# A down quarter inside its own up projection, padded bias rows, and an earlier setup

## The edit

The rows of b2, the ones that multiply them, and the rows of ln_b and their weights become 128 partitions deep, with zeros beyond the true rows. w1 and w2 get semaphores of their own, and the gates, the w2 mean, the low part of w1 and the centring of w2 (in four pieces) move to the front; the b2 work and the gated layer-norm products move behind `take_h2T` of the first step. The first down quarter of a step runs between experts six, seven and eight of its own up projection in every step, as only the last step had it; the second quarter runs at the start of the next body. `mask_q` moves ahead of `scale(f, 1)`, the exponential of the gate behind the first attention exponential, and the fillers that keep TensorE busy at the start are set anew. Cut to its core, eight columns of indent taken off:

```diff
@@ -76,7 +76,7 @@
...
 b2_mean = sb("b2_mean", [EXPERTS, 1])
-b2_rows = sb("b2_rows", [2, EXPERTS, D], f32r)
+b2_rows = sb("b2_rows", [P, EXPERTS, D], f32r)
 b2_high = sb("b2_high", [EXPERTS, D], f32r)
...
@@ -84,11 +84,11 @@
...
 mask16 = sb("mask16", [P, 2, KEYS], bf16)
-ones = sb("ones", [2, P])
+ones = sb("ones", [P, P])
 one = sb("one", [P, 1])
...
 table = sb("table", [P, 1])
-ones_r = sb("ones_r", [2, P], f32r)
+ones_r = sb("ones_r", [P, P], f32r)
 mhalf = sb("mhalf", [P, 8])
...
@@ -99,7 +99,7 @@
...
 ln_gG = sb("ln_gG", [P, BATCH, EXPERTS, D])
-ln_bG = sb("ln_bG", [EXPERTS, BATCH, D])
+ln_bG = sb("ln_bG", [P, BATCH, D])
...
@@ -134,7 +134,7 @@
...
 wexp = sb("wexp", [P, TILES, EXPERTS])
-wexpT = sb("wexpT", [EXPERTS, STEP])
+wexpT = sb("wexpT", [P, STEP])
 hid = sb("hid", [P, EXPERTS, CH, STEP])
...
@@ -156,7 +156,9 @@
...
 loaded_ffn, loaded_f, loaded_rest = sem("loaded_ffn"), sem("loaded_f"), sem("loaded_rest")
+loaded_w1, loaded_w2 = sem("loaded_w1"), sem("loaded_w2")
 b2_moved = sem("b2_moved")
+ones_s, pad_s = sem("ones_s"), sem("pad_s")
 set_pool, set_act, set_pe = sem("set_pool"), sem("set_act"), sem("set_pe")
...
@@ -218,7 +220,7 @@
...
-F_LOADS = [(w1, "w1"), (w2, "w2"), (b2, "b2"), (ln_b, "ln_b")]
+F_LOADS = [(b2, "b2"), (ln_b, "ln_b")]
 ALL_F = 16 * (len(F_LOADS) + 1)
...
@@ -239,12 +241,15 @@
...
     load_pack("ffn", loaded_ffn)
+    sp.dma_start(whole(w1), t["w1"]).then_inc(loaded_w1, 16)
+    sp.dma_start(whole(w2), t["w2"]).then_inc(loaded_w2, 16)
     for dst, name in F_LOADS:
...
     sp.wait_ge(set_b2, 1)
+    sp.wait_ge(pad_s, 1)
     for row, part_of_b2 in enumerate((b2_high, b2_low)):
...
@@ -261,11 +266,17 @@
...
     g.memset(one[:, :], 1.0)
-    g.memset(ones[:, :], 1.0)
+    g.memset(ones[:, :], 0.0).then_inc(ones_s, 1)
+    pool.wait_ge(ones_s, 1)
+    g.memset(ones[0:2, :], 1.0)
     g.memset(hT[:, :, 0:BLK], 0.0)
...
     pool.wait_ge(set_pool, 2)
+    g.memset(b2_rows[:, :, :].bitcast(fp32), 0.0)
+    g.memset(ln_bG[:, :, :], 0.0)
+    g.memset(wexpT[:, :], 0.0).then_inc(pad_s, 1)
+    pool.wait_ge(pad_s, 1)
     for half in range(2):
...
@@ -331,52 +342,56 @@
     def low_w1(h):
...
             pool.wait_ge(w1_hi_s, 1)
-        ee = slice(h * HALF, (h + 1) * HALF)
+        ee = slice(h * HALF // 2, (h + 1) * HALF // 2)
         g.tensor_tensor(w1_lo[:, ee, :, :], w1[:, ee, :, :], w1_hi[:, ee, :, :].bitcast(fp32),
...
     def set_w2():
...
         pool.wait_ge(w2_mean_s, 1)
-        g.tensor_tensor(w2[:, :, :], w2[:, :, :], bc(w2_mean[:, :], 2, D), ALU.subtract).then_inc(w2_s, 1)
+        for q in range(4):
+            rows = slice(q * EXPERTS * CH // 4, (q + 1) * EXPERTS * CH // 4)
+            g.tensor_tensor(w2[:, rows, :], w2[:, rows, :], bc(w2_mean[:, rows], 2, D),
+                            ALU.subtract).then_inc(w2_s, 1)
     def gated_ln(b):
...
             pool.wait_ge(gates_s, 1)
+            pool.wait_ge(loaded_f, ALL_F)
         g.tensor_tensor(ln_gG[:, b, :, :], ln_g[:, :, :], bc(gates[:, b, 1, :], 1, EXPERTS), ALU.mult)
-        g.tensor_tensor(ln_bG[:, b, :], ln_b[:, :], gates[0:EXPERTS, b, 1, :], ALU.mult).then_inc(lng_s, 1)
+        g.tensor_tensor(ln_bG[0:EXPERTS, b, :], ln_b[:, :], gates[0:EXPERTS, b, 1, :], ALU.mult).then_inc(lng_s, 1)
     def front(n):
         rstd_front(n)
+        rstd_front(n + 1)
+        for h in range(4):
+            low_w1(h)
+        set_w2()
     def body(i, att, ffn, nxt):
         n, f = i + 1, i - 1
-        if nxt:
+        if nxt and i > 0:
             rstd_front(n)
...
             coefficients(f, 0)
-        if i == 0:
-            low_w1(0)
         if ffn:
...
         if i == 0:
-            set_w2()
             add_b_o(0)
-            low_w1(1)
         if nxt:
...
             add_experts(f, 0)
-        if i == 1:
-            gated_ln(1)
         if att:
...
         if i == 0:
+            pool.wait_ge(h2_s, 1)
             gated_ln(0)
+            gated_ln(1)
         if ffn:
...
@@ -478,26 +493,26 @@
...
         a.activation(center_r[:, :], center[:, :], ACT.Copy)
-        act.wait_ge(loaded_f, ALL_F)
+        act.wait_ge(loaded_w1, 16)
         a.activation(w1_hi[:, :, :, :], w1[:, :, :, :], ACT.Copy).then_inc(w1_hi_s, 1)
...
     def body(i, att, ffn, nxt):
         n, f = i + 1, i - 1
-        if ffn:
+        if i == STEPS:
             exp_weight(f)
-        if i == STEPS:
             square_sum(f, 0)
...
             exp(i, 0)
+        if ffn and att:
+            exp_weight(f)
+            square(f, 0)
+        if att:
             exp(i, 1)
...
             exp(i, 2)
-        if ffn and att:
-            square(f, 0)
-        if att:
             take_probT(i, 1)
...
@@ -612,7 +627,9 @@
...
             dve.wait_ge(lnb_done, f)
-        v.tensor_copy(wexpT[:, :], U[1][0:EXPERTS, 0:STEP]).then_inc(wT_out, 1)
+        if f == 0:
+            dve.wait_ge(pad_s, 1)
+        v.tensor_copy(wexpT[0:EXPERTS, :], U[1][0:EXPERTS, 0:STEP]).then_inc(wT_out, 1)
     def add_ln_b(f):
...
@@ -742,10 +759,14 @@
...
-    def gated_out():
+    def gated_w_o():
...
         v.tensor_tensor(w_oG[:, :, :], bc(w_o[:, :], 1, BATCH), gates[:, :, 0, :], ALU.mult)
+
+    def gated_b_o():
+
+        dve.wait_ge(bias_o_s, 1)
         v.tensor_tensor(b_oG[:, :, :], bc(b_o[:, :], 1, BATCH), gates[:, :, 0, :], ALU.mult).then_inc(b_o_s, 1)
...
     def sum_b_o():
@@ -763,20 +784,25 @@
...
     def set_w2_mean():
+        dve.wait_ge(loaded_w2, 16)
         pre.link(v.reduce_sum(w2_mean[:, :], w2[:, :, :], axis=AX))
...
     def front(n):
...
         set_gates_abs()
+        set_gates()
         dve.wait_ge(loaded_att, 16)
+        gated_w_o()
         mask_q(n)
         sum_b_o()
+        gated_b_o()
         stats_front(n + 1)
...
         shift(n, 3)
+        set_w2_mean()
     def body(i, att, ffn, nxt):
...
@@ -786,26 +812,22 @@
...
             normed_front(n)
-        if i == 0:
-            set_gates()
         if ffn and att:
...
             zsum(f, 1)
-        if i == 0:
-            set_ffn_bias()
-            set_w2_mean()
-            gated_out()
-        if ffn and att:
-            scale(f, 1)
         if nxt:
             mask_q(n)
+        if ffn and att:
+            scale(f, 1)
         if att:
...
             take_h2T(i)
+        if i == 0:
+            set_ffn_bias()
         if ffn and att:
...
@@ -909,7 +931,7 @@
     def up(i, e):
...
             if i == 0:
-                pe.wait_ge(w1_lo_s, 2)
+                pe.wait_ge(w1_lo_s, 4)
             pe.wait_ge(h2_s, i + 1)
...
@@ -985,7 +1007,7 @@
...
     def down_start(f, q):
         if f == 0 and q == 0:
-            pe.wait_ge(w2_s, 1)
+            pe.wait_ge(w2_s, 4)
             pe.wait_ge(b2_moved, 32)
...
@@ -1048,27 +1070,26 @@
...
     def front(n):
         turn_x(n)
-        keep_warm(6)
+        keep_warm(3)
         proj_k(n)
...
         bias_of_v()
-        keep_warm(6)
+        keep_warm(2)
         pe.wait_ge(mask_s, 1)
...
     def body(i, att, ffn, nxt):
...
         if ffn and att:
-            down(f, 0, 0)
+            down(f, 1, 0)
+            down(f, 1, 1)
         if i == 0:
-            keep_warm(5)
+            keep_warm(8)
         if att:
             turn(i, 0)
-        if ffn and att:
-            down(f, 0, 1)
         if i == 0:
...
@@ -1084,10 +1105,6 @@
...
             keep_warm_last(2)
-        if ffn and att:
-            down(f, 1, 0)
-        if i == 0:
-            keep_warm(1)
         if att:
...
@@ -1096,14 +1113,12 @@
...
             values(i, 1)
-        if ffn and att:
-            down(f, 1, 1)
-        if att:
             turn(i, 3)
-            values(i, 2)
         if nxt:
...
             proj_q(n)
+        if att:
+            values(i, 2)
         if ffn and att:
...
@@ -1135,13 +1154,9 @@
...
             up(i, 5)
-        if i == STEPS - 1:
             down(i, 0, 0)
-        if att:
             up(i, 6)
-        if i == STEPS - 1:
             down(i, 0, 1)
-        if att:
             up(i, 7)
...
```

More of the change, by code:

```diff
@@ L794, in body @@
                     zsum(f, 1)
-                if i == 0:
-                    set_ffn_bias()
-                    set_w2_mean()
-                    gated_out()
+                if nxt:
+                    mask_q(n)
                 if ffn and att:
                     scale(f, 1)
-                if nxt:
-                    mask_q(n)
                 if att:
```

## What the kernel has to compute

```python
mod = (silu(c) @ wmod).reshape(2, 6, 1, -1)
sa, ca, ga, sb, cb, gb = (mod[:, k] for k in range(6))
ga = sign(ga) * maximum(abs(ga), 0.25); gb = sign(gb) * maximum(abs(gb), 0.25)
h = layernorm(x) * (1 + ca) + sa
x = x + ga * windowed_attention(h)            # causal, the last 32 keys
h = layernorm(x) * (1 + cb) + sb
ew, ei = top_k(h @ gate_w, 2); ew = softmax(ew)
for each expert e:
    o = gelu(h @ w1[e] + b1[e]) @ w2[e] + b2[e]
    y[e] = layernorm(h + o) * ln_g[e] + ln_b[e]
x = x + gb * sum over e of wE[e] * y[e]       # wE is zero outside the top two
```

## The kernel as it stood

| what | before |
|---|---|
| median of 3 runs | 299.12 us (298.89 to 300.03) |
| the profiled execution's own time | 298.0 us |
| its span in the profile | 296.0 us |
| busy PE / DVE / ACT / POOL | 251.6 / 186.1 / 158.0 / 134.3 us |
| granted TensorE clock, mean of the span | 0.952 of full speed |
| the same at 20 to 30, 30 to 38, 38 to 46 us | 0.74, 0.63, 0.50 |
| the same from 54 to 281 us | 1.00 |
| chain that ended last: PE, DVE, ACT, POOL | 46%, 22%, 16%, 10% of the span |

### Its profile

The page is one execution under the profiler, slowest core; times in us unless marked ns, Lnnn a source line. Parts: engine busy times, 40 slices in busy tenths (PEclk is TensorE's granted clock), DMA queues, the critical chain, the costliest instruction groups (busy, mean ns, idle before and its releaser), DMA issues.

```text
span 296.0 us, 7767 instructions
## 1 busy us (share of the span) xinstructions
PE 251.6 (85%) x3058; PEld 203.0 (69%) x3058; DVE 186.1 (63%) x570; ACT 158.0 (53%) x419; POOL 134.3 (45%) x245
## 2 busy tenths in 40 slices
PE   7949149898998989898989899898989898999980
PEld 3627149686876868686878687777868686777860
DVE  2599856446594668637874668465954686455065
ACT  2354304854387356935585538635783659336650
POOL 5132741028752457045722665255613570268066
PEclk9977656999999999999999999999999999999996
DMA  7910000000000000000000000000000000000000
GB/s 214 364 57 3 1 2 0 0 3 2 2 19 3 2 2 7 14 2 0 3 18 2 2 2 18 3 4 2 18 2 2 0 3 18 3 2 0 20 0 18
DMA packets 5651, 6.22 MB, mean 21 GB/s; under 512 B 336, under 2 KB 5104, under 8 KB 5360
## 3 DMA queue, kind: packets, MB, share of 16 engines
q1 hardware_dynamic: 5616, 5.74, 5.9%
HBM read 4.68 MB, written 1.05 MB: 19 GB/s over the span
## 4 chain that ended last, share of the span: by engine, by line
PE 46%; DVE 22%; ACT 16%; POOL 10%; issue 5%; DMA 1%; POOLq 0%; ACTq 0%; DVEq 0%
ACT hid L469 9%; PE z L980 9%; PE turns L843 5%; PE score L944 5%; DVE q_st L573 4%; PE score L952 4%; DVE xn L553 3%; PE turns L845 3%; ACT L447 3%; PE turns L844 3%; POOL zrstd L299 3%; DVE ypart L641 2%; POOL rstd L329 2%; PE score L1024 2%; PE score L963 2%
## 5 line engine op out<-in xcount | busy, mean ns | idle before, releaser
L469 ACT ACTIVATE hid<-turns,pack_ffn 128x256 f32<-128x256 f32 x128 | 50.5, 473 | 46.4 <-PE turns L845 46.4
L980 PE MATMUL z<-w,hid 128*128 128x128 f32 x480 | 66.6, 284 | 0.0
L980 PEld LDWEIGHTS z<-w,hid 128*128 128x128 f32 x480 | 57.5, 191 | 8.6 <-issue 8.3
L298 POOL TENSOR_SCALAR zvar<-zss 128x4 f32<-128x4 f32 x32 | 8.7, 273 | 92.1 <-DVE zss L627 81.5
L843 PE MATMUL turns<-h_hi,w_hi 128*128 128x256 f32 x128 | 40.3, 315 | 5.0 <-ACT hid L469 4.8
L312 POOL TENSOR_TENSOR ypart<-ypart 128x256 f32<-128x256 f32 (+1 forms) x60 | 36.0, 600 | 15.5 <-DVE ypart L641 12.5
L641 DVE SCALAR_TENSOR_TENSOR ypart<-z,zcoef,ln_gG 128x128 f32<-128x128 f32 x120 | 34.1, 340 | 11.8 <-POOL zcoef L303 11.8
L844 PE MATMUL turns<-h_lo,w_hi 128*128 128x256 f32 x128 | 36.5, 285 | 0.0
L845 PE MATMUL turns<-h_hi,w_lo 128*128 128x256 f32 x128 | 36.5, 285 | 0.0
L299 POOL TENSOR_TENSOR zrstd<-zvar,mhalf 128x4 f32<-128x4 f32 x32 | 32.3, 1008 | 2.7
L843 PEld LDWEIGHTS turns<-h_hi,w_hi 128*128 128x128 f32 x128 | 24.7, 193 | 9.8 <-ACT hid L469 9.5
(11 more groups left out here) (138 smaller groups left out, 459.6 us busy)
## 6 DMA issues: line engine op xcount, KB each, us to landing
w<-in_w SPq DMA_DIRECT2D x2, 1024.0 KB
out_x<-yout SPq DMA_DIRECT2D x8, 128.0 KB, 1.8
x_tokens<-in_x SPq DMA_DIRECT2D x1, 896.0 KB, 7.3
ln_g<-in_ln_g SPq DMA_DIRECT2D x1, 512.0 KB
pack_mod<-in_pack_mod SPq DMA_DIRECT2D x1, 385.0 KB, 3.0
pack_proj<-in_pack_proj SPq DMA_DIRECT2D x1, 193.0 KB, 4.4
pack_att<-in_pack_att SPq DMA_DIRECT2D x1, 130.5 KB, 4.3
x_tokens<-in_x SPq DMA_DIRECT2D x1, 128.0 KB, 3.0
```

What stands on the lines that cost most here:

```text
L469: last = a.activation(hid[:, e, c, :], U[(e + 1) % 2][:, c * STEP:(c + 1) * STEP], ACT.Gelu, bias=b1[:, e, c:c + 1])
L980: last = mm(z_bank(f, q)[:, e * D:(e + 1) * D], hid[:, ee, c, tt * P:(tt + 1) * P], w2[:, ee * CH + c, :], start=False, stop=e == HALF - 1 ...
```

## Expected

Outside the start, a chain passing between engines (PE and ACT alternating, DVE before the attention result) was taken to bound a step. 299.1 - 9 (steps) - 6 (start) = 284 us; predicted 284.5 us, range 277.5 to 293.

## On the chip

Faster: a run takes 7.4% less time than it did.

The changed kernel takes 277.3 us (276.38 to 277.44) against 299.0 us (298.61 to 300.03) before. The ratio is 0.926, with a 95% interval of 0.923 to 0.929: 21.7 us less. The span of the profiled execution fell from 296.0 to 275.5 us, by 20.5 us.

The account below looks back on a forecast made before the run.

Parts of the forecast that it names:

- the steps: Seven steps: each gains 1.3 us, attention stretch gain less the up projection's cost, 9 us in all.
- the start: Start: with gates, w2 and w1 prepared earlier, the up projection begins at 40 instead of 46.35 us, 6 us less.
- the padding: Down quarters: padding removes load gaps such as the 0.36 us ahead of the two-row product, 0.3 us a quarter.
- the price of the quarter in the up phase: Up projection: the down quarter between experts six to eight costs 2 us in each of seven steps.
- what the attention stretch earns: Before the attention result: about 3.3 of 5.1 us of DVE's waits go, so a step gains 1.3 us.
- this gate wait: Start: layer-norm products beside b2 work ahead of the gate copy, awaited by the second expert; 6 us counted, not 8.

Follow-up runs that it names:

- the two made from the kernel before: Kernel before with only the query masks moved ahead of the second scaling: 297.5 us; kernel before with only the padding: 293.0 us.

## Review

### Why the prediction fell short

The prediction said faster, 284.5 us with a range of 277.5 to 293 us. The kernel took 277.3 us: the direction was right, the gain of 21.7 us was half as large again as the 14.5 us forecast. Two terms of its sum were wrong in opposite directions and partly cancel: the steps, put at 9 us, earned far more, and the start, put at 6 us, far less.

**The main cause.** The gain lies in the steps: the stretch from a step's first turn to its attention result fell from 13.42 to 8.97 us, and a step from 31.87 to 29.34 us, at the same full clock. In the kernel before TensorE set the first 7.5 us of that stretch. Behind the second down quarter a chain of short answers set the rest: its squares on ACT, their sums on DVE, the coefficients on POOL, the second scaling on DVE and then the query masks (chain of a middle step, start us, us, what):

```profile
161.44 0.61 ACT zsq L442
...
162.07 0.70 DVE zss L627
...
163.12 1.02 POOL zrstd L299
...
164.71 0.86 DVE ypart L641 x3
165.57 1.81 DVE q_st L573 x4
```

The largest part of the gain is the new place of the query masks: they now fill the 1.69 us in which DVE waited for POOL's coefficients. With them alone put back behind the second scaling, the kernel took 287.7 us, 10.4 us more, with that 1.69 us wait back in every middle step. Next comes the padding: without it the kernel took 284.4 us, 7.1 us more. The moved down quarter, which is the most visible part of the diff, is nearly a trade: with it put back the kernel took 279.0 us. In a middle step it wins 2.15 us before the attention result and pays 1.98 us in the up phase; in the last step it wins 2.33 us, and in the first it pays 1.86 us. These losses were measured one part at a time and overlap, so they do not add up to the gain.

**Right: the price of the quarter in the up phase.** It was put at 2 us a step, from the two idle times ACT showed in the last step before. Measured: 1.98 us in each of six middle steps, and 1.86 us in the first. Counting it in seven steps was right, since of the eight only the last had paid it before; there the up and GELU phase got 0.40 us shorter.

**Too small: what the attention stretch earns.** This is the step that failed. The prediction let 3.3 of 5.1 us of DVE's waits go, without saying which would stay, for 1.3 us a step and 9 us in all. Measured were 4.45 us in the stretch and 2.53 us in a step: 15.5 us in six steps and 3.3 us in the last, and 1.2 us more behind the last GELU, for which the sum had no term. Of four DVE waits there (1.19, 2.23, 0.64 and 1.69 us) only 0.98 us of one is left. Two things were missed. The masks take 1.90 us and the wait was 1.69, so all of it could be filled. And the padding was counted at 0.3 us for a quarter and only against the up phase, though a step without it was 0.97 us longer, and the 1.2 us behind the last GELU went with it (16.99 us without the padding, 15.78 with it). The gaps lie on the path wherever TensorE sets the pace. In the changed kernel it does for most of the stretch, as the chain of a middle step shows (start us, us, what):

```profile
119.42 0.44 PE turns L903 x2
...
123.17 0.23 PE z L1023
123.40 0.89 PE z L1002 x8
...
124.67 1.02 PE turns L927 x16
125.69 1.09 PE z L1002 x8
126.78 0.46 PE score L1046 x4
```

The step's first turn is at 116.18; up to 119.4 the chain lies mostly with DVE, which makes the expert weights and the next norm. From 119.42 PE follows on PE to the attention product at 126.78, and the bias product and the eight behind it take 0.23 and 0.89 us, where the kernel before took 0.42 and 1.09 us in the same places.

**Wrong: the start.** It was to earn 6 us; by the second step it had earned 0.5. The earlier setup did let the up projection begin at 39.65 instead of 46.35 us. Then 3.83 us went to the gate copy, which stood behind b2 work on DVE, and 1.86 us to the inserted quarter. The prediction had already charged the quarter among its seven steps, so by its own count the start earned about 2.4 us. Products at half the clock took part of the rest: 5.3 us of the phase ran so, where the kernel before had 2.65 us. The prediction named this gate wait but allowed only 2 us for it. With the b2 work moved behind the gate copy, the phase ended 2.9 us earlier and the kernel took 274.2 us. The b2 instructions behind POOL show the size that was missed: a DVE product on 8x128 elements took 2.17 us and a copy 2.67 us while POOL's products of 2.41 and 2.33 us ran, against 0.28 and 0.21 us in the kernel before, where POOL was idle. The Trainium skill, on the page "SBUF — State Buffer", section "Who interferes with whom", says that DVE and POOL share a pair of ports under an exclusive lock. The trace agrees, since each of the two ended within 0.2 us of a POOL instruction's end.

**Not separated.** The exponential of the gate behind the first attention exponential and the third value product behind the projections were changed in all runs but the two made from the kernel before. Their share isn't known. The chain of the changed kernel runs through that exponential, so it need not be nothing.

### What to carry to other kernels

Where an in-order engine waits for a short answer from another, look for independent work of that length further down its queue; here taking back one swap of two calls on DVE cost 10 of the 22 us gained. But price each part against the next bound as well as against the wait it removes: the same swap alone, in the kernel before, was worth 1.12 us a step at full clock instead of 1.76, because TensorE was the next bound, and the kernel's time fell by only 1 us. And small setup work put ahead of a gate should be checked against what the engine beside it is doing at that moment.

### What the runs showed of the hardware

A weight load of 2 rows between loads of 128 rows starts late, and so does the load behind it: 0.36 and 0.24 us of idle time a quarter, none when zeros fill the 128 rows. In the kernel before the 2-row load started at 157.06 us, 0.31 us behind the start of the product ahead of it and near that product's modelled end at 157.14; in the changed kernel the 128-row load starts together with that product, at 138.85 us. The load itself costs the same, 0.18 us with 2 rows and 0.19 with 128. Zero padding of an operand can therefore be faster than the small one.

The Trainium skill, on the page "TensorE: Matmul & The Clock Gate", section "Part 3: Packing small matmuls — row/col tiling", lists a weight load as overlapping with products in flight only when its row group differs; the same section also lets a load into the background weight buffer go ahead. The list alone does not fit the trace: the 128-row load at 138.62 us started while a product of all 128 rows, 138.61 to 139.01 us, was in flight, and the load that did wait was the one of other depth. The measurement decides here. Which of the two lets the load go ahead, no run shows.
